# A two-step graph network kernel: the slots of step 0 in another order, and the test for ties behind the first replacement

## Chip, cores and metric

One core of one Trainium2 chip. The metric is device microseconds of one execution; lower is better. The kernel before has a median of 933.75 us over 3 runs (933.62 to 935.45).

## What is computed

N = 2048 nodes, 256 features, two steps. `h = relu(layernorm(x))`; S is the given 2048 x 2048 matrix plus the identity; Rf and Rb are S divided by its row sums and by its column sums. The parts of the reference that matter:

```
for s in range(2):
    A = _adj_from_feats(Xa, W1, W2, W3)     # softmax over logits, cut to the nucleus of 0.9
    Xf = Rf @ Xf
    Xb = Rb @ Xb
    Xa = A @ Xa
    Z = Z + (Xf @ U1[s] + Xb @ U2[s] + Xa @ U3[s])
Y = X + Z          # then a layernorm with gamma and beta, and x added
```

`_adj_from_feats` sorts each row of the logits, keeps the largest entries until their softmax mass reaches 0.9, and renormalises. Of equal values at the edge only as many as are needed are kept; these are the ties.

## The kernel before

The 2048 rows are 16 tiles of 128. Step 0 is one loop of 16 slots, step 1 another; between them lie the projections for step 1 and 16 rounds that multiply by the U matrices. Every engine has its own program, written out by hand, and the engines meet at semaphores only. What one slot n of step 0 does:

- TensorE (`tensor`, L829 to L849): `s_transposes(n, j)` (L753) turns a quarter of the S tile, four 128x128 blocks, into bank `trp[j % 2]`, for j = 0 to 3; `sh_products` (L763, L764) multiplies the turned tile with h in two halves, into `acc`; `logits(0, n+1)` (L721, L722) fills `lg`; for tile a = n-2, `turn_flags` (L740) turns a column of 128 flags into a row, `p_transposes` (L797) turns the masked row of probabilities quarter by quarter through the same two banks, and `ax_products` (L811) multiplies it with h into `ms`.
- ScalarE (L1048 to L1064): `copy_hi` (L1000) copies a turned quarter as `st_hi`, `exponentials` (L1007) computes e and its sum, `copy_pt` (L1033) empties the banks of turned probabilities, `row_sums` (L1027), and `relu_sum` (L1013) and `sign_sum` (L1021) measure the mass above a guessed threshold; `copy_out` (L1037) scales the finished product.
- VectorE (L1580 to L1592): `row_maximum` (L1319); `read_acc` (L1541, L1542); `read_flags` (L1468) takes the largest of the 128 flags; `split_lo` (L1324) subtracts `st_hi` from the turned quarter; `mask` loads the flag into a register and branches on it (L1476 to L1478), then zeroes e below the threshold `t_star` (L1491) and takes a reciprocal (L1493); `search` for tile n-1 is two `window_half` (L1336 and eight MAX8, L1339), `window_sums` (L1344 to L1346), four rounds of `window_ranks` (L1359 to L1364), and `window_end` (L1372 to L1376).
- POOL (L510 to L521): `judge` (L489 to L495) makes the flag after a search, `grow` (L433, L435), `square_guess` (L459 to L468) sets the search's threshold, `add_diagonal` (L420) adds the identity to the S tile, `first_guess` (L442 to L445) sets the threshold for the sums, `add_columns` (L425) is a DMA that accumulates the column sums.
- SP: `store_half` writes `st_hi` and `st_lo` to memory for step 1, `load_s` loads S tiles two slots ahead.

A quarter j >= 2 of S may be turned only when `split_lo` j-2 has emptied its bank; a quarter of the probabilities when the bank's last reader is done. `sh_products(n, 0)` waits for splits 0 and 1, `sh_products(n, 1)` for splits 2 and 3.

Ties: `flag` holds how many tied values a row must lose, or 1024 where the search failed. In step 0 none is removed unless a flag is set. In step 1 two rounds of eight are always removed: `cut_ties` (L1458 makes eight marks a round, L1462 is MATCH_REPLACE8 over the whole row). `open_mask` branches first, to `mend_..` if the flag is 17 or more (further rounds, or a new search); that code stands at the end of VectorE's program and branches back to `keep_..`.

Of the kernel before, what the change touches and what calls it, by code (L numbers as in the profile page):

```python
# [39 lines left out]
NT = N // P  # L40
# [67 lines left out]
def gnn_kernel(nc, x, adj, w1, w2, w3, u1, u2, u3, gamma, beta, out):  # L108
    ctx = ExitStack()
    with ctx:  # L110
# [270 lines left out]
        def _(pool):  # L381
# [128 lines left out]
            for n in range(-1, NT + 2):  # L510
                if live(n - 2):
                    judge(0, n - 2)
                if live(n):
                    grow(0, n)
                if live(n - 1):
                    square_guess(n - 1)
                if live(n + 1):
                    add_diagonal(n + 1)
                if live(n):
                    first_guess(0, n)  # L520
                    add_columns(n)  # L521
# [74 lines left out]
        def _(pe):  # L596
# [232 lines left out]
            for n in range(NT):  # L829
                a = n - 2  # L830
# [85 lines left out]
        def _(act):  # L916
# [131 lines left out]
            for n in range(NT):  # L1048
                a = n - 2
                if live(n - 3):  # L1050
                    copy_out(n - 3)
                for j in range(4):
                    copy_hi(n, j)
                exponentials(0, n)
                if live(a):
                    copy_pt(a, 0)
                    copy_pt(a, 1)
                row_sums(n)
                if live(a):
                    copy_pt(a, 2)  # L1060
                relu_sum(0, 0, n)
                if live(a):
                    copy_pt(a, 3)
                sign_sum(0, 0, n)  # L1064

# [164 lines left out]
        def _(dve):  # L1230
# [239 lines left out]
            before_mend, flag_of, replacements = {}, {}, {}  # L1470

            def open_mask(s, a):
                k, ga = a % NK, NT * s + a
                always = ALWAYS_CUT[s]
                dve.wait_ge(flag_read, ga + 1)
                flagged = V.value_load(worst[0:1, k:k + 1], min_val=0, max_val=2 * BAD)  # L1476
                before_mend[s, a], flag_of[s, a] = nc.cur_bb, flagged
                dve.br_cmp(flagged, 8 * always + 1, on_true=f"mend_{s}_{a}", on_false=f"keep_{s}_{a}", comp_op="IS_GE")  # L1478
                nc.switch_bb(f"keep_{s}_{a}")
                if always:  # L1480
                    replacements[s, a] = cut_ties(s, k, 0, always)
                    seq.step(next(replacements[s, a]))
                    seq.step(next(replacements[s, a]))
# [16 lines left out]
            def mend(s, a):  # L1500

                k, always = a % NK, ALWAYS_CUT[s]
                nc.switch_bb(f"mend_{s}_{a}", parent=before_mend[s, a])
                mended, flagged = nc.cur_bb, flag_of[s, a]
                dve.br_cmp(flagged, IS_BAD, on_true=f"retry_{s}_{a}", on_false=f"cut_{s}_{a}_{always}", comp_op="IS_GE")
                for i in range(always, max(ROUNDS)):
                    nc.switch_bb(f"cut_{s}_{a}_{i}")
                    for ins in cut_ties(s, k, i, i + 1):
# [212 lines left out]
```

## Time and profile before

| | us |
|---|---|
| median of 3 runs | 933.75 (933.62 to 935.45) |
| the profiled execution's own time | 932.75 |
| its span (first to last instruction) | 931.0 |
| TensorE busy | 824.2 (89%) |
| VectorE busy | 734.8 (79%) |
| ScalarE busy | 559.2 (60%) |
| POOL busy | 555.8 (60%) |

Mean granted clock of TensorE: 0.957 of full. The times of the rows below are counted from the span's start. Step 0's loop runs from about 41 to 359 us, the work between the steps to about 520 us, step 1's loop to about 923 us. A busy time is a sum over instructions; TensorE's matmuls overlap, so that the distance from one start to the next is shorter than the duration printed. An idle time in brackets stands before the instruction, with what ended it; "issue" means that nothing in the profile ended it.

### The profile page before, as it was taken

The numbers are of one execution on the slowest core, as the hardware profiler recorded it, in microseconds if no ns is written. First come the engines' busy times: TensorE is split into PE (matmuls) and PEld (weight loads), VectorE is DVE, ScalarE is ACT, GpSimd is POOL, SyncE is SP. The second block draws the span as 40 slices with busy tenths as digits, with TensorE's granted clock in tenths as the row PEclk, the third lists the DMA queues.
The fourth block names the chain that finished last, engine by engine and source line by source line (L and its number), as shares of the span: only waits on it lengthen the run. The fifth ranks groups of instructions, "written<-read, shape, count | busy, mean of one in ns | idle before, by whom it ended". The sixth has DMA issues, their size and how long they took to land. (4 is left out here: it accounts for less than half of the span.)

```text
span 931.0 us, 14258 instructions
## 1 busy us (share of the span) xinstructions
PE 824.2 (89%) x4326; PEld 691.5 (74%) x4326; DVE 734.8 (79%) x1972; ACT 559.2 (60%) x775; POOL 555.8 (60%) x1421
## 2 busy tenths in 40 slices
PE   5897999999999989989988898979869988879996
PEld 5775887778887777869878777768657776667775
DVE  6758899899999898625468888889699888878962
ACT  5474666656666655336866766777747776863122
POOL 4044455565455553126897888878858888886120
PEclk9887999999999999989999999989979999999998
DMA  5077667776777664000000422221202223420311
GB/s 190 2 245 219 202 219 201 221 232 181 202 227 205 215 192 114 1 1 1 1 1 1 182 91 92 91 92 52 106 27 91 90 91 100 184 91 18 130 74 52
DMA packets 25335, 110.01 MB, mean 118 GB/s; under 512 B 2976, under 2 KB 10912, under 8 KB 19104
## 3 DMA queue, kind: packets, MB, share of 16 engines
q1 hardware_dynamic: 22944, 92.23, 27.2%
q0 software_dynamic: 2304, 16.78, 9.3%
q8 instruction: 35, 0.57, 0.3%
q14 instruction: 52, 0.43, 0.2%
HBM read 73.35 MB, written 35.65 MB: 117 GB/s over the span
## 5 line engine op out<-in xcount | busy, mean ns | idle before, releaser
L1033 ACT COPY pt<-trp 128x512 f32<-128x512 f32 x128 | 72.0, 588 | 147.9 <-PE trp L797 144.0
L811 PE MATMUL ms<-xa,pt 128*128 128x256 f32 x512 | 128.7, 402 | 20.4 <-ACT pt L1033 20.0
L1013 ACT ACTIVATE junk<-e,tr 128x2048 fp8e4<-128x2048 f32 x64 | 128.1, 2002 | 24.6 <-POOL tr L311 16.2
L1021 ACT ACTIVATE junk<-e,tr 128x2048 fp8e4<-128x2048 f32 x64 | 128.3, 2004 | 3.7
L811 PEld LDWEIGHTS ms<-xa,pt 128*128 128x128 f32 x512 | 99.7, 203 | 37.2 <-issue 24.2
L811 PE MATMUL ms<-hy,pt 128*128 128x256 f32 x512 | 115.9, 379 | 0.8 <-ACT pt L1033 0.8
L1339 DVE MAX8 cand<-win 128x8 f32<-128x128 f32 x512 | 105.3, 280 | 2.2
L811 PEld LDWEIGHTS ms<-hy,pt 128*128 128x128 f32 x512 | 94.8, 190 | 13.4 <-issue 1.2
L763 PE MATMUL acc<-h_split,st_hi 128*128 128x512 f32 x256 | 96.6, 415 | 0.0
L797 PE MATMUL trp<-ident,e 128*128 128x128 f32 x512 | 73.0, 283 | 26.4 <-DVE p_inv L1493 26.3
L1336 DVE SCALAR_TENSOR_TENSOR win<-e,tr 128x1024 f32<-128x1024 f32 x64 | 82.7, 1292 | 15.2 <-POOL tr L311 13.7
L797 PEld LDWEIGHTS trp<-ident,e 128*128 128x128 f32 x512 | 63.1, 146 | 38.4 <-DVE p_inv L1493 30.3
L489 POOL TENSOR_SCALAR cut<-found 128x1 f32<-128x1 f32 x32 | 21.3, 666 | 115.8 <-DVE pick L1376 103.0
L1319 DVE TENSOR_REDUCE neg_max<-lg 128x1 f32<-128x2048 f32 x32 | 73.0, 2281 | 16.1 <-PE lg L722 16.1
L1462 DVE MATCH_REPLACE8 e<-ties,e 128x2048 f32<-128x2048 f32 x36 | 82.0, 2277 | 0.0
L1491 DVE SCALAR_TENSOR_TENSOR e<-e,t_star 128x2048 f32<-128x2048 f32 x32 | 75.3, 2354 | 7.5 <-issue 5.5
L764 PE MATMUL acc<-h_split,st_lo 128*128 128x256 f32 x256 | 73.0, 285 | 0.0
L1007 ACT ACTIVATE e<-lg,neg_max 128x2048 f32<-128x2048 f32 x32 | 63.2, 1976 | 8.9 <-DVE neg_max L1319 8.6
L1324 DVE TENSOR_TENSOR st_lo<-trp,st_hi 128x512 fp32r<-128x512 f32 x64 | 43.5, 686 | 20.5 <-ACT st_hi L1000 20.1
L763 PEld LDWEIGHTS acc<-h_split,st_hi 128*128 128x128 f32 x256 | 50.1, 196 | 10.4
L1000 ACT CAST st_hi<-trp 128x512 fp32r<-128x512 f32 x64 | 37.4, 586 | 32.9 <-PE trp L753 31.8
L721 PE MATMUL lg<-k_hi,q_both 128*128 128x512 f32 x128 | 53.4, 417 | 3.9 <-DVE k_lo L1273 2.3
(227 smaller groups left out, 2088.1 us busy)
## 6 DMA issues: line engine op xcount, KB each, us to landing
s_rows<-in_adj_dram SPq DMA_DIRECT2D x16, 1024.0 KB, 8.4
st_store<-st_hi SPq DMA_DIRECT2D x32, 512.0 KB, 3.1
st_store<-st_lo SPq DMA_DIRECT2D x32, 512.0 KB, 4.0
colacc<-in_adj_dram POOLq DMA_DIRECT2D x16, 1024.0 KB, 11.1
st_even<-st_store SPq DMA_DIRECT2D x8, 2048.0 KB, 7.8
st_odd<-st_store SPq DMA_DIRECT2D x8, 2048.0 KB, 8.0
x_in<-in_x_dram SPq DMA_DIRECT2D x4, 512.0 KB, 5.5
x_again<-in_x_dram SPq DMA_DIRECT2D x1, 2048.0 KB, 12.1
```

Of the source, the lines that this page charges most:

```text
L763: nc.tensor.matmul(acc[:, :], st_hi[:, half, b, :], h_split[:, j, :], start=(j == 0), stop=False)
L764: last = nc.tensor.matmul(acc[:, 0:D], st_lo[:, half, b, :], h_split[:, j, 0:D], start=False, stop=(j == NT - 1))
L797: last = nc.tensor.transpose(trp[j % 2][:, b * P:(b + 1) * P], e[:, a % NK, cols], ident[:, :])
L811: last = nc.tensor.matmul(ms[:, 0:D], pt[:, j % 2, b, :], rhs[:, i, :], start=(i == 0), stop=(i == NT - 1))
L1013: nc.scalar.activation(junk[:, :], e[:, k, :], ACT.Relu, bias=tr[:, k, 0:1], scale=-1.0, accum_out=gs[:, k, 0:1], saturate=False).then_inc ...
L1021: nc.scalar.activation(junk[:, :], e[:, k, :], ACT.Sign, bias=tr[:, k, 0:1], scale=-1.0, accum_out=gs[:, k, 1:2], saturate=False).then_inc ...
L1033: nc.scalar.copy(pt[:, j % 2, :, :], trp[j % 2][:, :]).then_inc(pt_copied, 1)
L1319: V.tensor_reduce(neg_max[:, k:k + 1], lg[:, :], AX_X, ALU.max, negate=True).then_inc(max_done, 1)
L1336: seq.step(V.scalar_tensor_tensor(win[:, :], part, tr[:, k, 0:1], part, ALU.is_lt, ALU.mult, accum_out=sc[:, 10 + h:11 + h]))
L1339: last = V.max(cand[:, h * NSEG // 2 + i, :], win[:, i * P:(i + 1) * P])
L1462: yield V.match_replace(row, ties[:, 8 * i:8 * i + 8], row, 0.0)
L1491: seq.step(V.scalar_tensor_tensor(e[:, k, :], e[:, k, :], t_star[:, k:k + 1], e[:, k, :], ALU.is_ge, ALU.mult, accum_out=p_sum[:, k:k + 1]))
```

## The change

Step 0's slots get another order on four engines. On TensorE the products of tile m-3 that were left over go to the start of slot m, among the first transposes of S; the flag is turned after all four; logits go ahead of the products with h. On VectorE the second half of the search and its ranks move from the end of slot n-1 to behind the row maximum of the next slot; the last split goes behind the mask, the first half of the search stays last. ScalarE's exponential comes first. On POOL the judge follows square_guess, and the diagonal goes last.

In step 1 VectorE now branches twice: ahead of the marks only to `retry_..` (a failed search), and after the first replacement has been issued to `mend_..` (17 or more ties). A drain stands at the head of `keep_..`.

```diff
 # POOL
-            for n in range(-1, NT + 2):
-                if live(n - 2):
-                    judge(0, n - 2)
-                if live(n):
-                    grow(0, n)
-                if live(n - 1):
-                    square_guess(n - 1)
-                if live(n + 1):
-                    add_diagonal(n + 1)
-                if live(n):
-                    first_guess(0, n)
-                    add_columns(n)
+            for m in range(-1, NT + 2):
+                if live(m):
+                    grow(0, m)
+                if live(m - 1):
+                    square_guess(m - 1)
+                if live(m - 2):
+                    judge(0, m - 2)
+                if live(m):
+                    first_guess(0, m)
+                    add_columns(m)
+                if live(m + 1):
+                    add_diagonal(m + 1)
 # TensorE
-                s_transposes(n, 0)
-                if live(a):
-                    turn_flags(0, a)
-                s_transposes(n, 1)
-                s_transposes(n, 2)
-                s_transposes(n, 3)
-                sh_products(n, 0)
-                if live(n + 1):
-                    logits(0, n + 1)
-                if live(a):
-                    p_transposes(0, a, 0, n)
-                    p_transposes(0, a, 1, n)
-                sh_products(n, 1)
-                if live(a):
-                    ax_products(0, a, 0)
-                    p_transposes(0, a, 2, None)
-                    p_transposes(0, a, 3, None)
-                    for j in range(1, 4):
-                        ax_products(0, a, j)
+            def first_products(a):
+                p_transposes(0, a, 2, None)
+                ax_products(0, a, 1)
+                p_transposes(0, a, 3, None)
+
+            for m in range(NT):
+                if live(m - 3):
+                    first_products(m - 3)
+                s_transposes(m, 0)
+                if live(m - 3):
+                    ax_products(0, m - 3, 2)
+                s_transposes(m, 1)
+                if live(m - 3):
+                    ax_products(0, m - 3, 3)
+                s_transposes(m, 2)
+                s_transposes(m, 3)
+                if live(m - 2):
+                    turn_flags(0, m - 2)
+                if live(m + 1):
+                    logits(0, m + 1)
+                sh_products(m, 0)
+                if live(m - 2):
+                    p_transposes(0, m - 2, 0, m)
+                    p_transposes(0, m - 2, 1, m)
+                sh_products(m, 1)
+                if live(m - 2):
+                    ax_products(0, m - 2, 0)
+            first_products(NT - 3)
+            ax_products(0, NT - 3, 2)
+            ax_products(0, NT - 3, 3)
 # ScalarE, the new order (the old one is L1048 to L1064)
+            for m in range(NT):
+                exponentials(0, m)
+                copy_hi(m, 0)
+                if live(m - 3):
+                    copy_pt(m - 3, 3)
+                copy_hi(m, 1)
+                if live(m - 3):
+                    copy_out(m - 3)
+                copy_hi(m, 2)
+                copy_hi(m, 3)
+                relu_sum(0, 0, m)
+                row_sums(m)
+                if live(m - 2):
+                    copy_pt(m - 2, 0)
+                    copy_pt(m - 2, 1)
+                sign_sum(0, 0, m)
+                if live(m - 2):
+                    copy_pt(m - 2, 2)
+            copy_pt(NT - 3, 3)
 # VectorE
-                if live(n - 1):
-                    read_acc(0, n - 1)
-                if live(n - 2):
-                    read_flags(0, n - 2)
-                for j in range(4):
-                    split_lo(n, j)
-                if live(n - 2):
-                    mask(0, n - 2)
-                if live(n - 1):
-                    search(0, n - 1)
+            def search_rest(a):
+                search_half(0, a, 1)
+                search_ranks(0, a)
+                search_end(0, a)
+
+            for m in range(NT):
+                if m:
+                    row_maximum(0, m)
+                if live(m - 2):
+                    search_rest(m - 2)
+                split_lo(m, 0)
+                split_lo(m, 1)
+                if live(m - 1):
+                    read_acc(0, m - 1)
+                split_lo(m, 2)
+                if live(m - 2):
+                    read_flags(0, m - 2)
+                    mask(0, m - 2)
+                split_lo(m, 3)
+                if live(m - 1):
+                    search_half(0, m - 1, 0)
+
+            search_rest(NT - 2)
 # VectorE, open_mask
-                dve.br_cmp(flagged, 8 * always + 1, on_true=f"mend_{s}_{a}", on_false=f"keep_{s}_{a}", comp_op="IS_GE")
-                nc.switch_bb(f"keep_{s}_{a}")
-                if always:
-                    replacements[s, a] = cut_ties(s, k, 0, always)
-                    seq.step(next(replacements[s, a]))
-                    seq.step(next(replacements[s, a]))
+                if not always:
+                    dve.br_cmp(flagged, 1, on_true=f"mend_{s}_{a}", on_false=f"keep_{s}_{a}", comp_op="IS_GE")
+                    nc.switch_bb(f"keep_{s}_{a}")
+                    return
+                dve.br_cmp(flagged, IS_BAD, on_true=f"retry_{s}_{a}", on_false=f"sure_{s}_{a}", comp_op="IS_GE")
+                nc.switch_bb(f"sure_{s}_{a}")
+                before_more[s, a] = nc.cur_bb
+                replacements[s, a] = cut_ties(s, k, 0, always)
+                seq.step(next(replacements[s, a]))
+                seq.mark(next(replacements[s, a]))
+                dve.br_cmp(flagged, 8 * always + 1, on_true=f"mend_{s}_{a}", on_false=f"keep_{s}_{a}", comp_op="IS_GE")
+                nc.switch_bb(f"keep_{s}_{a}")
+                V.drain()
 # VectorE, mend: the rounds no longer drain after a replacement, and retry goes back to sure_.. in step 1
-                    for ins in cut_ties(s, k, i, i + 1):
-                        drained(ins)
+                    parts = cut_ties(s, k, i, i + 1)
+                    drained(next(parts))
+                    next(parts)
+                    if not always:
+                        V.drain()
```

## Rows read from the trace of the kernel before

**Rows 1.** The page: busy time of each engine; the replacements (instructions | busy, mean ns).

```profile
PE 824.2 (89%) x4326; PEld 691.5 (74%) x4326; DVE 734.8 (79%) x1972; ACT 559.2 (60%) x775; POOL 555.8 (60%) x1421
...
L1462 DVE MATCH_REPLACE8 e<-ties,e 128x2048 f32<-128x2048 f32 x36 | 82.0, 2277 | 0.0
```

**Rows 2.** Windows: busy time of PE, PEld, DVE, ACT, POOL; clock, DMA share, GB/s.

```profile
120.00:140.00 20.00, 18.86 (x108) 15.88 (x107) 18.13 (x53) 12.81 (x17) 11.15 (x26) 1.00 0.64 199
```

**Rows 3.** VectorE's timeline, slots 4, 9 and 15: start, duration (us), instruction, [idle before].

```profile
118.39 2.29 DVE L1319 TENSOR_REDUCE neg_max<-lg 128x1 f32<-128x2048 f32 x1
...
218.37 2.29 DVE L1319 TENSOR_REDUCE neg_max<-lg 128x1 f32<-128x2048 f32 x1
...
221.56 0.67 DVE L1324 TENSOR_TENSOR st_lo<-trp,st_hi 128x512 fp32r<-128x512 f32 x1
...
223.66 0.69 DVE L1324 TENSOR_TENSOR st_lo<-trp,st_hi 128x512 fp32r<-128x512 f32 x1 [0.58 <-ACT st_hi L1000]
...
225.49 2.35 DVE L1491 SCALAR_TENSOR_TENSOR e<-e,t_star 128x2048 f32<-128x2048 f32 x1 [0.29 <-issue]
...
228.01 1.29 DVE L1336 SCALAR_TENSOR_TENSOR win<-e,tr 128x1024 f32<-128x1024 f32 x1
...
234.03 0.22 DVE L1344 TENSOR_SCALAR sc<-sc 128x1 f32<-128x1 f32 x1
...
238.31 2.29 DVE L1319 TENSOR_REDUCE neg_max<-lg 128x1 f32<-128x2048 f32 x1
...
338.59 2.29 DVE L1319 TENSOR_REDUCE neg_max<-lg 128x1 f32<-128x2048 f32 x1
...
341.78 1.28 DVE L1324 TENSOR_TENSOR st_lo<-trp,st_hi 128x512 fp32r<-128x512 f32 x2
```

**Rows 4.** TensorE's timeline in slot 9, one that waited, and three groups of products.

```profile
222.38 0.63 PE L753 MATMUL trp<-ident,s_rows 128*128 128x128 f32 x4 [0.64 <-DVE st_lo L1324]
...
234.70 5.35 PE L811 MATMUL ms<-hy,pt 128*128 128x256 f32 x24
```

**Rows 5.** The timeline of slot 2: TensorE's wait, VectorE's first split.

```profile
77.97 0.59 PE L740 MATMUL ms<-ident,flag 128*1 128x128 f32 x2 [5.92 <-POOL flag L495]
...
79.06 0.67 DVE L1324 TENSOR_TENSOR st_lo<-trp,st_hi 128x512 fp32r<-128x512 f32 x1
```

**Rows 6.** VectorE's timeline, mask of tile 15 of step 0.

```profile
387.76 2.35 DVE L1491 SCALAR_TENSOR_TENSOR e<-e,t_star 128x2048 f32<-128x2048 f32 x1 [0.75 <-DVE worst L1468]
```

**Rows 7.** POOL's timeline in slot 9.

```profile
220.12 0.30 POOL L495 TENSOR_SCALAR flag<-guess_pad,cut 128x1 f32<-128x1 f32 x1
...
225.63 2.34 POOL L468 TENSOR_SCALAR tr<-guess_pad 128x1 f32<-128x1 f32 x1
...
229.57 0.56 POOL L442 TENSOR_TENSOR guess_pad<-full,expo 128x1 f32<-128x1 f32 x1
...
230.49 0.24 POOL L444 TENSOR_SCALAR tr<-guess_pad 128x1 f32<-128x1 f32 x1
```

**Rows 8.** VectorE's timeline in step 1: marks of an unmended tile, and mended tiles.

```profile
675.02 0.29 DVE L1458 TENSOR_SCALAR ties<-count_up,cut,t_star 128x16 f32<-128x16 f32 x1 [5.15 <-issue]
...
746.67 0.32 DVE L1458 TENSOR_SCALAR ties<-count_up,cut,t_star 128x16 f32<-128x16 f32 x1
...
769.40 2.27 DVE L1319 TENSOR_REDUCE neg_max<-lg 128x1 f32<-128x2048 f32 x1
...
773.01 0.29 DVE L1458 TENSOR_SCALAR ties<-count_up,cut,t_star 128x8 f32<-128x8 f32 x1 [1.34 <-issue]
...
776.12 0.29 DVE L1458 TENSOR_SCALAR ties<-count_up,cut,t_star 128x16 f32<-128x16 f32 x1 [0.38 <-issue]
...
824.80 0.29 DVE L1458 TENSOR_SCALAR ties<-count_up,cut,t_star 128x8 f32<-128x8 f32 x1 [3.63 <-issue]
```

More of the change, by code:

```diff
@@ L1047, in _ @@
             copy_means(0)
[L1048 to L1051, printed above, removed]
-                for j in range(4):
[L1053 to L1064, printed above, removed]
+            for m in range(NT):
[17 more added lines that the diff above has]
+            copy_pt(NT - 3, 3)
             copy_out(NT - 3)
@@ L1468, in read_flags @@
                 V.tensor_reduce(worst[0:1, k:k + 1], row, AX_X, ALU.max).then_inc(flag_read, 1)
-            before_mend, flag_of, replacements = {}, {}, {}
+            before_mend, before_more, flag_of, replacements = {}, {}, {}, {}
             def open_mask(s, a):
@@ L1502, in mend @@
                 k, always = a % NK, ALWAYS_CUT[s]
-                nc.switch_bb(f"mend_{s}_{a}", parent=before_mend[s, a])
+                nc.switch_bb(f"mend_{s}_{a}", parent=before_more[s, a] if always else before_mend[s, a])
                 mended, flagged = nc.cur_bb, flag_of[s, a]
-                dve.br_cmp(flagged, IS_BAD, on_true=f"retry_{s}_{a}", on_false=f"cut_{s}_{a}_{always}", comp_op="IS_GE")
+                if not always:
+                    dve.br_cmp(flagged, IS_BAD, on_true=f"retry_{s}_{a}", on_false=f"cut_{s}_{a}_0", comp_op="IS_GE")
+                    nc.switch_bb(f"cut_{s}_{a}_0")
                 for i in range(always, max(ROUNDS)):
-                    nc.switch_bb(f"cut_{s}_{a}_{i}")
-                    for ins in cut_ties(s, k, i, i + 1):
-                        drained(ins)
+                    if i > always:
+                        nc.switch_bb(f"cut_{s}_{a}_{i}")
+                    parts = cut_ties(s, k, i, i + 1)
+                    drained(next(parts))
+                    next(parts)
+                    if not always:
+                        V.drain()
                     if i + 1 < max(ROUNDS):
@@ L1513, in mend @@
                         dve.br(f"keep_{s}_{a}")
-                nc.switch_bb(f"retry_{s}_{a}", parent=mended)
+                nc.switch_bb(f"retry_{s}_{a}", parent=before_mend[s, a] if always else mended)
                 if s == 0:
@@ L1529, in mend @@
                         drained(V.memset(cut[:, k:k + 1], 0.0))
-                for ins in cut_ties(s, k, always, max(ROUNDS)):
-                    drained(ins)
-                dve.br(f"keep_{s}_{a}")
+                if always:
+                    dve.br(f"sure_{s}_{a}")
+                else:
+                    for ins in cut_ties(s, k, 0, max(ROUNDS)):
+                        drained(ins)
+                    dve.br(f"keep_{s}_{a}")
             def read_acc(s, u):
@@ L1579, in _ @@
             split_h(12, 16)
-            for n in range(NT):
-                if n:
-                    row_maximum(0, n)
-                if live(n - 1):
-                    read_acc(0, n - 1)
-                if live(n - 2):
-                    read_flags(0, n - 2)
-                for j in range(4):
-                    split_lo(n, j)
-                if live(n - 2):
-                    mask(0, n - 2)
-                if live(n - 1):
-                    search(0, n - 1)
+            def search_rest(a):
[19 more added lines that the diff above has]
+            search_rest(NT - 2)
             read_acc(0, NT - 1)
```

2 lines of the change are left out of this document (removed).

## The prediction

> **What bounds the kernel now.** I read the page's engine line first [rows 1]: TensorE 89% busy, VectorE 79%. Neither says which wait matters, so I went to the windows: an inner slot of step 0 lasts 20 us, and in it TensorE is busy 18.86 us and VectorE 18.13 us [rows 2]. Both are nearly full, and both are in the loop. From slot 4's row maximum to slot 15's, 11 slots take 338.59 - 118.39 = 220.2 us, 20.0 us each [rows 3].
>
> VectorE's instructions of one slot in order [rows 3] show where its 1.2 us of idleness lie: all between the first split of a transposed block and the mask. Two of four blocks fit into the two banks; blocks 2 and 3 can be transposed only once splits 0 and 1 have emptied the banks, then ScalarE copies, then VectorE subtracts, and VectorE has nothing else queued there (0.58 us before the third). TensorE stands still in the same place, 0.64 us of it before quarter 2 [rows 4], 1.14 us a slot in all (20.0 - 18.86). So the two engines wait for each other in a chain of short steps, in every slot. The fill has one large hole, 5.92 us of TensorE waiting for slot 2's flag [rows 5]. In step 1 the chain that ended last passes mostly through waits and VectorE's mask; what matters there for this change are the tests for ties [rows 8].
>
> **Step 0, VectorE.** Old slot, start to start, from rows 3 and my cuts:
> - row maximum, reading of the accumulator and of the flags, to the first split: 221.56 - 218.37 = 3.19 us, the flags 0.19 of it;
> - first split to mask 225.49 - 221.56 = 3.93;
> - mask and reciprocal 228.01 - 225.49 = 2.52;
> - two halves of the search 234.03 - 228.01 = 6.02; sums, ranks, end 238.31 - 234.03 = 4.28. Together 19.94.
>
> New slot: 3.00 (the 3.19 without the flags: some 2.2 for the maximum and 0.8 for read_acc), 2.52, 6.02 and 4.28 stay, 15.82. The splits no longer wait: search_rest (7.3 us) stands between row maximum and first split, so blocks 0 and 1 are ready long before; between split 1 and split 2 comes read_acc (0.8). Two splits back to back take 1.28 us less their overlap, 0.61 each (the last row of [rows 3]), four 2.44. Split 2 is ready 2.10 us after the start of split 0 (223.66 - 221.56, the same chain), and reached after 0.61 + 0.61 + 0.80 = 2.02: wait 0.1. What gets worse is the test for ties. Now its register load runs beside the last split and shows 0.29 us; in the new order read_flags stands directly ahead of the mask, as at step 0's end, where reduce to mask costs 0.27 + 0.75 = 1.02 [rows 6] instead of 0.19 + 0.29. Sum 15.82 + 2.44 + 0.10 + 1.02 = 19.38, less about 0.05 where the next row maximum needn't wait for the last MAX8: 19.35, or **0.65 us less per slot**. Below this it can't go by much (19.2); above, it ends at 20.0 if the waits all come back.
>
> **Step 0, TensorE.** Its work stays. 18.86 us busy, plus what the new order leaves: 0.15 between transposes 2 and 3 (split 1 starts 0.61 after split 0; a group of four shows 0.63 with its tail [rows 4]), and some 0.35 for the flag. The flag: POOL's judge takes 220.12 + 0.30 - 218.37 = 2.05 us from the end of the search [rows 7], and the new order gives it splits 0 and 1, read_acc and split 2 as cover (2.7 us); the turned flag is there at about 2.7. If that cover were gone the judge would cost up to 2.05. So TensorE needs 19.2 to 19.4 us: the two engines come out nearly equal, and I take 19.35 for the pair. The products of tile m-3 now lie between transposes 0, 1 and 2, where TensorE would otherwise stand idle during search_rest.
>
> The other queues. By the same schedule ScalarE has 12.8 us of work [rows 2] in 19.35; its exponential waits for copy 2 of tile m-2 and starts about 2 us later than its maximum allows, costing nothing, since hi 0 and hi 1 still have some 3 us before split 0. SP: half 1's store moves behind the mask, the load of S tile m+2 still waits for row_sums(m), and lands about 10 us ahead of its diagonal. POOL: the diagonal and the accumulating DMA go last, 8 us ahead of use. All hidden.
>
> **Fill and end.** Slot 2's first split stands at 79.06 now [rows 5]. Tile 0's whole search, 10.3 us, ends at 79.06 - 3.19 = 75.87, so it begins at 65.6. Newly it begins some 0.8 us later, an estimate, since the exponential (2.0 us) goes ahead of slot 0's copies and is only partly hidden: half 0 ends at 69.4, and 2.2 for row maximum 2 plus 7.3 for the rest give 78.9, the same. TensorE still waits there about 6 us, and I expect the same low-clock stretch behind it. From there to slot 4's first split (118.39 + 3.19 = 121.58) it takes 42.5 us now; newly 2 x 19.35 plus 1.6 for the slower TensorE, 40.3: 2.2 less. Then 11 slots x 0.65 = 7.2. At the end the flag of tile 14 comes some 0.4 us later, measured from slot 15's first split. Step 0: -2.2 - 7.2 + 0.4 = **-9.0 us** (bounds: 0 and -12).
>
> **Step 1, the test moved.** An unmended tile: the test for 17 runs beside row maximum (746.67 follows without a gap) [rows 8]. Newly the second test runs beside the first MATCH_REPLACE8 (2.28 us) and a drain stands behind it; drains behind that operation ended with it, so 0.05 us each, 0.8 for all 16 if none is hidden; I take zero.
> A mended tile ([rows 1] count 36 replacements where 32 are fixed: four of them) jumps to far code. From the row maximum's end (771.67) 1.34 us pass until its first instruction, then its replacement, then 0.38 us for the way back [rows 8]. How long the code takes to come shows at tile 14, which has no row maximum beside it: 3.63 us, less 0.75 for the test [rows 6], 2.9. Newly the marks (0.43) and the first replacement (2.28, to 2.71 after the maximum) run meanwhile: the code is there at 0.45 + 2.9 + 0.1 = 3.45, so 0.75 shows instead of 1.34, and the mend's own replacement then hides the way back. Gain 0.6 + 0.4 = 1.0 for this tile and the same for the first mended one. One tile waited 5.15 us on its way back (at 675 us); 2.3 are hidden, 3.0 with the rest. At tile 14, 0.7 shows instead of 2.9: 2.3 with little on the way back. Sum 7.3. The time to fetch varies from tile to tile, and a part may be given back to POOL's chain, so I take **-6.5** (bounds 0 and -9).
>
> The Trainium skill ("Runtime: NRT & Kernel Launch", Instruction fetch mechanics) says that a taken branch to code outside the resident pages stalls for a fetch. By that the way back, a taken branch too, would cost as much as the way out each time; the rows show 0.4 us for three of four, and I go by them.
>
> **Sum.** 932.75 (the profiled execution's own time; span 931.0) - 9.0 - 6.5 = 917.25; the median of the runs shown is 1.0 above that execution: **918.3**.
>
> **Rivals.**
> 1. *The pair hands its gain back (chance 0.27).* Flag test plus a late flag: if split 2 and the flag each come 0.2 us late and TensorE's fill is longer, a slot takes 19.8 to 19.9, step 0 gives 2 us, and step 1 some 5: 926. For it: TensorE and VectorE are within 0.2 us of each other, and each cross wait adds to both. Against: every such wait was longer before.
> 2. *First guess caught behind the mask, slower (0.08).* In rows 7 a POOL instruction on one column, like the 0.24 us one below it, takes 2.34 where it starts inside the mask's 2.35. Newly first_guess follows the judge and must write its threshold before the mask starts. Flag end to threshold: 0.2 + 230.49 + 0.24 - 229.57 = 1.37 us; flag end to mask: 0.65 + 1.02 = 1.67. Margin 0.3 us. From the point where first_guess starts 0.3 us later, its last operation waits for the mask and then for the next window pass, until 8.1 us after split 0; relu and row sums (4.2 us together by the same schedule, an estimate) end at 12.4, and tile m-2's first copy at 13.0. Its products must begin 11.5 us after split 0: from there four groups of eight products (5.35 us for 24 [rows 4]) and four groups of transposes, 8.7 us, lead to the next slot's transposes 2 at 20.2. So 1.5 us late, 20.85 a slot, +9.4 for step 0 and nothing from the fill, less 6.5: 933.75 + 9.4 + 0.4 - 6.5 = 937.
> The Trainium skill's page "SBUF — State Buffer" (SBUF: two separate sides) calls the port pair that VectorE and POOL share an exclusive lock, held by whichever starts first. By that VectorE's mask would also wait for a POOL operation already under way, here the diagonal, moved next to the mask; that would add up to 0.45 us a slot, 5 us in all. The mask's rows show 2.35 us beside POOL work, so I leave it out of the sum and in the range.
> 3. *No visible change (0.05).* Step 0's slot is held at 20.0 by something that no row shows, and mends gain little.
>
> **Chances.** Forecast 0.60 (range of its own 913 to 922), rival 1 0.27, rival 2 0.08, rival 3 0.05. A tenth of rival 1 and part of rival 3 fall within 0.2% (1.9 us), which is about what a measurement can tell from no change. Faster 0.86, same 0.05, slower 0.09. Range 911 to 928: it takes in the step-0 bound of -12 with step 1 at -9, and rival 1.
>
> **What would show it.** Right: row maxima of slots 4 to 15 19.2 to 19.5 us apart; no wait before splits 1 and 3 and under 0.2 before split 2; 0.75 us idle between flag reading and mask; TensorE's wait ahead of transposes 2; gaps before a mended tile's marks under 1 us. Wrong: a wait for POOL's threshold before ScalarE's relu sums that ends with the mask, or slots over 19.8.

## The result

The changed kernel takes 923.82 us (median of 4 runs, 921.35 to 927.07); the kernel before, run beside it, 933.68 us. Ratio 0.9906, 95% interval 0.9881 to 0.9932: 1% faster. A second comparison of 6 against 11 runs gave 923.74 against 933.38 us, ratio 0.9895 [0.9864, 0.9926]. Ratios and intervals here and below are taken over all fast runs, so that they differ a little from the quotient of the medians, and one run of the kernel before, of 1632.23 us, was slow and is left out of the ratio. The forecast was 918.3, with a range of 911 to 928. The sign and the range hold. The forecast's own range of 913 to 922 does not, and the terms did not come out as written: step 0, which should have given 9 us, lost 3.4.

### The profile page after: what moved, and what is told of

The parts are those of the page before. It is cut to its first block, busy times and chain, and to the rows that moved or that the text cites. A ratio compares the mean times of both kernels' runs of the same rounds, so it can differ in the third digit from the quotient of the medians.

```text
span 925.3 us, 14269 instructions
## 1 busy us (share of the span) xinstructions
PE 827.1 (89%) x4326; PEld 690.3 (75%) x4326; DVE 734.3 (79%) x1972; ACT 563.0 (61%) x775; POOL 551.3 (60%) x1421
## 4 chain that ended last, share of the span: by engine, by line
POOL 15%; DVE 13%; PE 9%; issue 7%; ACT 5%; DVEq 1%; POOLq 0%; ACTq 0%
PE ms L812 5%; DVE e L1473 4%; ACT junk L1023 2%; POOL lo L301 2%; POOL hi L303 2%; DVE cand L1350 2%; DVE win L1347 1%; DVE e L1509 1%; POOL guess_pad L415 1%; DVE top L1370 1%; DVE cand L1375 1%; POOL tr L311 1%; PE trp L798 1%; POOL guess_pad L292 1%; PE acc L778 1%
## 5 line engine op out<-in xcount | busy, mean ns | idle before, releaser
L812 PE MATMUL ms<-xa,pt 128*128 128x256 f32 x512 | 130.9, 407 | 22.0 <-ACT pt L1043 21.8
L812 PE MATMUL ms<-hy,pt 128*128 128x256 f32 x512 | 120.4, 379 | 0.8 <-ACT pt L1043 0.8
L812 PEld LDWEIGHTS ms<-hy,pt 128*128 128x128 f32 x512 | 92.7, 190 | 12.0 <-issue 1.2
L1509 DVE SCALAR_TENSOR_TENSOR e<-e,t_star 128x2048 f32<-128x2048 f32 x32 | 78.1, 2441 | 21.5 <-issue 19.5
L433 POOL TENSOR_SCALAR guess_pad<-neg_max,pre_guess 128x1 f32<-128x1 f32 x32 | 21.9, 684 | 118.5 <-issue 85.2
L764 PE MATMUL acc<-h_split,st_hi 128*128 128x512 f32 x256 | 91.9, 399 | 0.0
L798 PE MATMUL trp<-ident,e 128*128 128x128 f32 x512 | 77.5, 282 | 15.1 <-DVE p_inv L1511 14.7
L1330 DVE TENSOR_REDUCE neg_max<-lg 128x1 f32<-128x2048 f32 x32 | 73.1, 2284 | 13.3 <-PE lg L723 12.8
L754 PE MATMUL trp<-ident,s_rows 128*128 128x128 f32 x256 | 40.5, 290 | 22.9 <-DVE st_lo L1335 22.9
L722 PE MATMUL lg<-k_hi,q_both 128*128 128x512 f32 x128 | 55.4, 433 | 3.9 <-DVE k_lo L1284 2.3
L489 POOL TENSOR_SCALAR cut<-found 128x1 f32<-128x1 f32 x32 | 26.3, 823 | 50.5 <-issue 40.2
```

Of the source, the lines that this page charges most:

```text
L764: nc.tensor.matmul(acc[:, :], st_hi[:, half, b, :], h_split[:, j, :], start=(j == 0), stop=False)
L798: last = nc.tensor.transpose(trp[j % 2][:, b * P:(b + 1) * P], e[:, a % NK, cols], ident[:, :])
L812: last = nc.tensor.matmul(ms[:, 0:D], pt[:, j % 2, b, :], rhs[:, i, :], start=(i == 0), stop=(i == NT - 1))
L1330: V.tensor_reduce(neg_max[:, k:k + 1], lg[:, :], AX_X, ALU.max, negate=True).then_inc(max_done, 1)
L1509: seq.step(V.scalar_tensor_tensor(e[:, k, :], e[:, k, :], t_star[:, k:k + 1], e[:, k, :], ALU.is_ge, ALU.mult, accum_out=p_sum[:, k:k + 1]))
```

## The profile after

The page's engine line and the replacements, as in [rows 1]; the count of replacements and their mean are the same.

```profile
PE 827.1 (89%) x4326; PEld 690.3 (75%) x4326; DVE 734.3 (79%) x1972; ACT 563.0 (61%) x775; POOL 551.3 (60%) x1421
...
L1473 DVE MATCH_REPLACE8 e<-ties,e 128x2048 f32<-128x2048 f32 x36 | 81.9, 2276 | 0.0
```

The windows, to be read with [rows 2]: two inner windows of step 0.

```profile
120.00:140.00 20.00, 18.86 (x108) 15.59 (x107) 18.03 (x52) 13.12 (x17) 10.44 (x25) 1.00 0.76 211
200.00:220.00 20.00, 18.86 (x107) 15.58 (x106) 17.99 (x53) 12.98 (x18) 10.34 (x25) 1.00 0.74 211
```

TensorE is busy 18.86 us in 20, to the hundredth what it was. With a slot of 19.35 us it would show 19.5. So the slot has not become shorter, and VectorE's timeline of slot 9 says where it is held. This answers to [rows 3]: start, duration, instruction, [idle before].

```profile
211.96 2.29 DVE L1330 TENSOR_REDUCE neg_max<-lg 128x1 f32<-128x2048 f32 x1
214.17 1.27 DVE L1347 SCALAR_TENSOR_TENSOR win<-e,tr 128x1024 f32<-128x1024 f32 x1
...
221.45 1.28 DVE L1335 TENSOR_TENSOR st_lo<-trp,st_hi 128x512 fp32r<-128x512 f32 x2
...
223.56 0.69 DVE L1335 TENSOR_TENSOR st_lo<-trp,st_hi 128x512 fp32r<-128x512 f32 x1
224.17 0.27 DVE L1479 TENSOR_REDUCE worst<-ms 1x1 int32<-1x128 f32 x1
225.79 2.58 DVE L1509 SCALAR_TENSOR_TENSOR e<-e,t_star 128x2048 f32<-128x2048 f32 x1 [1.35 <-issue]
...
228.50 0.67 DVE L1335 TENSOR_TENSOR st_lo<-trp,st_hi 128x512 fp32r<-128x512 f32 x1
229.09 1.28 DVE L1347 SCALAR_TENSOR_TENSOR win<-e,tr 128x1024 f32<-128x1024 f32 x1
...
232.09 2.29 DVE L1330 TENSOR_REDUCE neg_max<-lg 128x1 f32<-128x2048 f32 x1
```

From maximum to maximum 20.13 us. Laid beside the prediction's sum:

| stretch | foreseen | measured |
|---|---|---|
| maximum, second half, ranks | 2.2 + 7.3 | 221.45 - 211.96 = 9.49 |
| splits 0, 1, read_acc, split 2 | 0.61 x 3 + 0.80 + 0.10 | 224.17 - 221.45 = 2.72 |
| flag reduce to mask | 1.02 | 225.79 - 224.17 = **1.62** |
| mask and reciprocal | 2.52 | 228.50 - 225.79 = **2.71** |
| split 3, first half | 0.61 + 3.01, less 0.05 | 232.09 - 228.50 = 3.59 |

The waits between the splits are gone as foreseen. Two things came instead: 0.60 us before the mask, and a mask of 2.58 us where it took 2.35. In the trace's record of the sequencer, which the timeline does not print, the register load of the flag lasts 0.91 us in this slot. In the same slot of the kernel before, beside the last split, it was 0.57 (0.57 to 0.76 in the slots from 3 on), and at the end of step 0, on which the prediction's 1.02 rested [rows 6], it is 0.31 in both kernels. One slot (the twelfth) takes 20.71: its load lasts 1.12, and the register instruction behind it starts 0.4 us late. In 9 of the 11 distances from slot 4 to slot 15 the figure is 20.12 or 20.13; with the two longer ones the mean is 20.20.

TensorE, POOL, and the ends of step 0, to be read with [rows 4 to 7]: TensorE's wait ahead of transposes 2, POOL's first guess and diagonal in slot 9; then VectorE's first splits of slots 2, 4 and 15, and the mask of tile 15.

```profile
222.28 1.23 PE L754 MATMUL trp<-ident,s_rows 128*128 128x128 f32 x8 [1.02 <-DVE st_lo L1335]
```

```profile
224.54 0.24 POOL L444 TENSOR_SCALAR tr<-guess_pad 128x1 f32<-128x1 f32 x1
...
226.34 2.35 POOL L420 TENSOR_TENSOR s_rows<-s_rows,ident 128x128 f32<-128x128 f32 x1
```

```profile
79.83 1.28 DVE L1335 TENSOR_TENSOR st_lo<-trp,st_hi 128x512 fp32r<-128x512 f32 x2
...
120.66 1.28 DVE L1335 TENSOR_TENSOR st_lo<-trp,st_hi 128x512 fp32r<-128x512 f32 x2
...
342.80 1.28 DVE L1335 TENSOR_TENSOR st_lo<-trp,st_hi 128x512 fp32r<-128x512 f32 x2
...
391.15 2.35 DVE L1509 SCALAR_TENSOR_TENSOR e<-e,t_star 128x2048 f32<-128x2048 f32 x1 [0.75 <-DVE worst L1479]
```

TensorE's idleness now lies ahead of transposes 2, because it waits for a VectorE that comes late. The first guess is written at 224.78, 1.0 us ahead of the mask. The diagonal starts 0.55 us inside the mask, and takes 2.35 us.

Step 1: the marks of an unmended tile and the seams of the four mended ones, to be read with [rows 8].

```profile
618.95 0.29 DVE L1469 TENSOR_SCALAR ties<-count_up,cut,t_star 128x8 f32<-128x8 f32 x1 [0.47 <-issue]
...
669.60 0.29 DVE L1469 TENSOR_SCALAR ties<-count_up,cut,t_star 128x8 f32<-128x8 f32 x1 [0.59 <-issue]
...
742.42 2.28 DVE L1473 MATCH_REPLACE8 e<-ties,e 128x2048 f32<-128x2048 f32 x1
744.78 0.09 DVE L1473 MATCH_VALUE_LOAD e<-ties,e 128x8 f32 x1
...
770.37 0.29 DVE L1469 TENSOR_SCALAR ties<-count_up,cut,t_star 128x8 f32<-128x8 f32 x1 [0.77 <-issue]
...
770.81 2.28 DVE L1473 MATCH_REPLACE8 e<-ties,e 128x2048 f32<-128x2048 f32 x1
773.16 0.09 DVE L1473 MATCH_VALUE_LOAD e<-ties,e 128x8 f32 x1
...
822.68 0.29 DVE L1469 TENSOR_SCALAR ties<-count_up,cut,t_star 128x8 f32<-128x8 f32 x1 [0.56 <-issue]
```

An unmended tile pays 0.05 us for the drain and the second test: from the first replacement to the next value load 2.36 us pass (742.42 to 744.78), where the kernel before needs 2.31, in the rows below. Over the ten unmended tiles from tile 2 on that is 0.5 us; the prediction worked out the 0.05 and took zero. The extra branch costs a mended tile 0.47 to 0.77 us, and the way back is hidden behind the mend's replacement (770.81 to 773.16, 2.35 us).

```profile
640.18 2.28 DVE L1462 MATCH_REPLACE8 e<-ties,e 128x2048 f32<-128x2048 f32 x1
642.49 0.09 DVE L1462 MATCH_VALUE_LOAD e<-ties,e 128x8 f32 x1
```

The mended tiles are 4, 6, 10 and 12. The last of them, whose marks stand beside no row maximum, is the one that the prediction calls tile 14. The groups of marks of step 1 say the same in one row each; the last figures are the idle time before them. First the kernel before, then the changed one.

```profile
L1458 DVE TENSOR_SCALAR ties<-count_up,cut,t_star 128x16 f32<-128x16 f32 (+1 forms) x19 | 5.7, 299 | 17.3 <-issue 15.0 <-DVE worst L1468 2.3
```

```profile
L1469 DVE TENSOR_SCALAR ties<-count_up,cut,t_star 128x16 f32<-128x16 f32 (+1 forms) x19 | 5.7, 300 | 5.9 <-DVE worst L1479 3.1 <-issue 2.9
```

**Where the time went, by stretches.** The marks are VectorE's first split of slots 2, 4 and 15, the mask of tile 15 of step 0, and the end of the span. Lengths in us, one profiled execution each. "Order" stands for the new slots, "test" for the moved test; both are in the changed kernel. The last column is how long TensorE's granted clock is at half (1.2 of 2.4 GHz) in the stretch that starts near 380 us; "low clock" means that throughout.

| kernel | start to split, slot 2 | to slot 4 | to slot 15 | to mask 15 | to the end | clock low |
|---|---|---|---|---|---|---|
| before | 79.1 | 42.5 | 220.2 | 46.0 | 543.2 | 3.4 |
| changed | 79.8 | 40.8 | 222.1 | 48.4 | 534.1 | 6.8 |
| changed, second execution | 79.5 | 41.4 | 222.3 | 48.3 | 534.7 | 6.8 |
| test only | 78.6 | 42.0 | 220.2 | 45.6 | 534.1 | 3.4 |
| test only, second | 75.5 | 42.4 | 220.2 | 45.9 | 532.7 | 3.4 |
| order only | 80.5 | 40.8 | 222.1 | 48.4 | 537.5 | 6.8 |

Before to changed, from the unrounded marks: +0.8, -1.7, +1.9, +2.4, -9.1, together -5.7, which is the difference of the spans (925.3 - 931.0).

## The experiments

**1. The moved test alone, and the order alone.** The first kernel is the one before with only `open_mask` and `mend` of the change; the second is the changed kernel with those two functions as they were.

```diff
 # test only: the kernel before, and
-                dve.br_cmp(flagged, 8 * always + 1, on_true=f"mend_{s}_{a}", on_false=f"keep_{s}_{a}", comp_op="IS_GE")
+                dve.br_cmp(flagged, IS_BAD, on_true=f"retry_{s}_{a}", on_false=f"sure_{s}_{a}", comp_op="IS_GE")
...
+                seq.mark(next(replacements[s, a]))
+                dve.br_cmp(flagged, 8 * always + 1, on_true=f"mend_{s}_{a}", on_false=f"keep_{s}_{a}", comp_op="IS_GE")
```

> The kernel before with the moved test alone; step 0 keeps the old order. Theory A (by the two traces: the new order of step 0 loses some 3 us, from slot 15 to the mask of tile 15, and the whole gain is the test's): 921 to 923 us, about 12 us under the kernel before, and at or below the changed kernel. Rival B (my prediction's split: the order brings 9, the test 6.5): 927 us. Either way the four mended tiles need 8.3 to 9.6 us from the end of their row maximum (or flag reading) to the mask, instead of 9.6 to 16.5, and step 0's slots are 20.0 us apart.

> The changed kernel with the old test for ties in step 1: only the order of step 0 is new. Theory A: 936 to 937 us, 2 to 4 us slower than the kernel before, slots 20.1 us apart, mask 2.58 us and register load 0.9 us in them. Rival B (my prediction): 924.7 us. A third view, that one mended tile's long way back (5.15 us) is an accident of the layout and not of the test: then this kernel may lose it too, and comes out near 930.

The test alone takes 918.38 us (6 runs, 915.21 to 922.27) against 931.44, ratio 0.9860 [0.9833, 0.9886]; the order alone 930.38 (927.47 to 933.01) against the same, ratio 0.9980 [0.9961, 0.9998]. So the test carries the gain and more. It did better than expected (921 to 923); of its 13 us the profiles show 9.1 and 10.5 in step 1 (543.2 against 534.1 and 532.7), and the rest was not traced to a place. The order alone was expected at 936 to 937, which was a miss; the third view, with 930, came true. It comes out even or slightly ahead, though by the table its step 0 ends 4.0 us later (1.4 at the start, 2.6 from slot 2 to mask 15: 311.3 against 308.7). What paid for that is in step 1, whose instructions are the same as before: 537.5 against 543.2. The trace shows where. The second mended tile of the kernel before waited 5.15 us on its way back [rows 8]; here it waits 0.39.

```profile
672.29 0.29 DVE L1469 TENSOR_SCALAR ties<-count_up,cut,t_star 128x16 f32<-128x16 f32 x1 [0.39 <-issue]
```

**2. Is that wait a property of the kernel before, or of one execution?** The kernel before once more, and the kernel before with 48 drains on VectorE ahead of step 1's first row maximum, which shift all later code.

```diff
+            for _ in range(48):
+                V.drain()
             row_maximum(1, 0)
```

> The kernel before once more, for its trace. If the long waits of the mended tile at 662 us (1.94 and 5.15 us) belong to the program, they are there again; if they are chance, they are gone or elsewhere, and a part of the difference between the two profiled executions, up to 7 us, is not the change's.

> The kernel before with 48 drains on VectorE ahead of step 1's first row maximum, which do nothing but shift all later code of VectorE. Theory (the 5.15 us way back and the 1.94 us ahead of the replacement of the tile mended at 662 us come from where that code lies, since the kernel before showed them in both of its traces and the kernel with the new order and the old test did not show 5 us): they are gone or at another tile, and the period from that row maximum to the next is 27 to 28 us instead of 32.6 to 34.3. Rival (they belong to the old test wherever the code lies): unchanged. The drains themselves cost under 2 us in a stretch where VectorE waits for TensorE.

The repeat waits again in the same place: 933.65 us, and this row.

```profile
673.46 0.29 DVE L1458 TENSOR_SCALAR ties<-count_up,cut,t_star 128x16 f32<-128x16 f32 x1 [3.66 <-issue]
```

The padded kernel takes 934.05 us, no less. Its second mended tile comes back after 0.39 us, but the fourth now waits both ways:

```profile
668.53 0.29 DVE L1458 TENSOR_SCALAR ties<-count_up,cut,t_star 128x16 f32<-128x16 f32 x1 [0.39 <-issue]
...
821.16 0.29 DVE L1458 TENSOR_SCALAR ties<-count_up,cut,t_star 128x8 f32<-128x8 f32 x1 [3.69 <-issue]
823.63 2.28 DVE L1462 MATCH_REPLACE8 e<-ties,e 128x2048 f32<-128x2048 f32 x1
...
829.02 0.29 DVE L1458 TENSOR_SCALAR ties<-count_up,cut,t_star 128x16 f32<-128x16 f32 x1 [3.11 <-issue]
```

There are also 2.47 us from the marks' start to the replacement's, where 0.45 is usual, as in the waiting tile of the kernel before. So with this code one mended tile in four meets a long wait, the same one in both traces of the kernel before and another one with the padding: which one depends on where the code lies. That the padding did not remove the time was a miss for the reading that the wait is an accident to be got rid of by shifting. From the end of the row maximum (for tile 12, of the flag's reduce) to the mask the four mended tiles take 47.8 and 46.1 us in the two traces of the kernel before, 46.1 with the padding, and 41.0 with the order alone, where none of the four waits long.

**3. What holds the register load?** The changed kernel, with the stores of the S tiles 1 to 15 cut to 128 of 2048 columns; step 1 reads tile 0's instead. It leaves out storing the transposed S.

```diff
+                    if u:
+                        src = part[:, half, :, :].rearrange("p b i -> p (b i)").bitcast(F32)[:, 0:64]
+                        sp.dma_start(st_store[u, :, m, 64 * half:64 * half + 64], src).then_inc(st_stored[half], 16)
+                        continue
...
-                             st_store[u].rearrange("p m n -> p (m n)")).then_inc(st_loaded[u % 2], 16)
+                             st_store[0].rearrange("p m n -> p (m n)")).then_inc(st_loaded[u % 2], 16)
```

> The changed kernel with the stores of S tiles 1 to 15 cut to 128 of 2048 columns; step 1 reads tile 0's for every tile, so this leaves out the storing of the turned S and its result is not the reference's. Theory (the flag's register load, 0.91 us in the changed kernel's slots, 0.61 before, 0.31 where no DMA runs, is held up by the stores that run beside it): the load takes 0.3 to 0.4 us and the slot 19.6 us. Rival (it is held up by VectorE's own work or by the order of the instructions): the load stays at 0.9 us and the slot at 20.1 us.

One run, 912.61 us. Its slots are 19.29 us, and VectorE's timeline shows both of the lost terms back; below it a window of 20 us, with the DMA share (0.47, against 0.74) and GB/s last.

```profile
215.62 0.27 DVE L1483 TENSOR_REDUCE worst<-ms 1x1 int32<-1x128 f32 x1
216.64 2.35 DVE L1513 SCALAR_TENSOR_TENSOR e<-e,t_star 128x2048 f32<-128x2048 f32 x1 [0.75 <-DVE worst L1483]
```

```profile
217.80 1.51 POOL L424 TENSOR_TENSOR s_rows<-s_rows,ident 128x128 f32<-128x128 f32 x1
```

```profile
200.00:220.00 20.00, 19.48 (x112) 16.41 (x111) 18.59 (x54) 13.74 (x18) 9.64 (x26) 1.00 0.47 115
```

Reduce to mask is 1.02 us, the figure of [rows 6]; the register load lasts 0.30 to 0.33 us from slot 3 on (0.55 in slot 2). So the load is long because of the stores' traffic. Busy DMA engines alone don't do it: in the changed kernel the load of slot 9 (0.91 us, at 224.48) and that of tile 14 behind the loop (0.31 us, at 363.37) both have the 16 engines full, the first with stores, the second with the loading of the U matrices in packets of 1 KB. The windows around the two:

```profile
224.00:225.00 1.00, 1.00 (x5) 0.82 (x6) 0.44 (x2) 0.31 (x2) 0.74 (x4) 1.00 1.05 401
363.00:364.00 1.00, 1.00 (x9) 0.80 (x8) 0.28 (x1) 0.36 (x1) 0.00 (x0) 1.00 1.01 354
```

Whether it is the direction of the stores or the size of their packets (4 KB) was not tried. The diagonal starts 1.16 us inside the mask here and no longer lengthens it. The slot was expected at 19.6 and is the one of the prediction (19.35) within 0.06, which leaves nothing else of size to explain.

**4. The diagonal, and the split as cover for the load.** Three versions of the changed kernel: the diagonal ahead of the judge; the last split between the reading of the flags and the mask; and both.

```diff
 # diagonal early
                     square_guess(m - 1)
+                if live(m + 1):
+                    add_diagonal(m + 1)
                 if live(m - 2):
...
-                if live(m + 1):
-                    add_diagonal(m + 1)
 # split between
                     read_flags(0, m - 2)
-                    mask(0, m - 2)
                 split_lo(m, 3)
+                if live(m - 2):
+                    mask(0, m - 2)
```

> The changed kernel with add_diagonal back ahead of the judge on POOL. Theory (the 2.58 us that the mask takes in slots 2 to 14, against 2.35 in slot 15, where no diagonal is added, come from the diagonal that starts inside it): the mask takes 2.35 us in every slot, and slots are 19.9 us apart instead of 20.13. Rival (the accumulating DMA's issue, 0.97 us on POOL, which also runs there, does it): the mask stays at 2.58 us. A risk of its own: the diagonal takes up to 1.6 us beside the search's passes and may push the judge and the first guess back, up to the point where a guess is caught behind the mask; then slots are over 20.5 us.

> The changed kernel with split 3 between the flag reading and the mask, so that the register load runs beside it. Theory (the exposed register load is the largest part of what my sum missed, 0.91 us long and 1.35 us with the branch, against 0.75 assumed): slots 19.5 us apart, step 0 some 7 us shorter, the kernel at 0.981 to 0.985 of the kernel before, about 915 to 917 us. Rival (TensorE, 18.9 us busy in a slot, holds the pair near 20.1 whatever VectorE saves): slots over 19.9 us, nothing gained over the changed kernel (0.99).

> Split 3 between flag reading and mask, and the diagonal ahead of the judge. By the theory that both costs add: slots 19.3 us apart, as with the small stores, ratio to the kernel before 0.978 to 0.982, 912 to 915 us. If TensorE is the bound: as the kernel with split 3 moved alone.

The diagonal early: slots of 19.89 us, 0.24 less, and 920.73 us in one run; about 3 us of its distance to the changed kernel's profiled execution stand ahead of slot 2, where 6.8 us of low clock take the place of 17.1. The mask is back at 2.35 in every slot and POOL's addition takes 0.46 us, with the load as long as before. The issue of the accumulating DMA still runs beside the mask, so the rival is out.

```profile
223.22 2.35 DVE L1509 SCALAR_TENSOR_TENSOR e<-e,t_star 128x2048 f32<-128x2048 f32 x1 [1.38 <-issue]
```

```profile
217.92 0.46 POOL L420 TENSOR_TENSOR s_rows<-s_rows,ident 128x128 f32<-128x128 f32 x1 [0.46 <-DMA s_rows<-in_adj_dram]
```

The split between: slots of 19.53 us, 0.60 less, and **915.39 us** (6 runs, 914.10 to 919.74) against 932.08, ratio 0.9835 [0.9803, 0.9867]. It is faster than the kernel before and than the changed one.

```profile
217.00 0.27 DVE L1479 TENSOR_REDUCE worst<-ms 1x1 int32<-1x128 f32 x1
217.19 0.67 DVE L1335 TENSOR_TENSOR st_lo<-trp,st_hi 128x512 fp32r<-128x512 f32 x1
218.61 2.58 DVE L1509 SCALAR_TENSOR_TENSOR e<-e,t_star 128x2048 f32<-128x2048 f32 x1 [0.75 <-issue]
```

The load still lasts 0.91 us, but 0.6 of it now lies beside a split that had to be done anyway. Both together: slots of 19.29 us, the sum of the two gains, yet 916.03 us (913.56 to 917.57), ratio 0.9838 [0.9805, 0.9871], the same as the split alone, and not the 912 to 915 expected. The slots' 11 x 0.24 = 2.6 us do not show in the medians. In the two profiles slots 4 to 15 take 215.1 and 212.8 us, but slots 2 to 4 take 39.6 and 41.7, and the stretch behind slot 15 46.1 and 47.8, each with a differently placed stretch of low clock. The profiled execution of the split alone (919.74) is also the slowest of its six, with 20.5 us of low clock from 396 us on. Whether that is so in every execution, two profiles can't say; this stays open.

**5. Does the order cost time, given the test?** The changed kernel and the test alone, once more, on one chip.

> The changed kernel itself, once more, beside the kernel before and the kernel with the moved test alone on one chip. Theory (the new order of step 0 costs time: its slot is 20.13 us against 20.02, its fill and end were 3.4 us later together): 922 to 926 us, 3 to 5 us above the test alone. Rival (the order costs nothing, the first comparison only met a slower run): within 1.5 us of the test alone.

> The kernel before with the moved test alone, once more on the chip of the changed kernel. Theory: 917 to 921 us as the first time, ratio to before 0.984 to 0.988, and 3 to 5 us under the changed kernel. Rival: both of this call alike, within 1.5 us.

923.74 us (920.89 to 928.01) and 919.00 us (916.82 to 922.34), ratios 0.9895 [0.9864, 0.9926] and 0.9857 [0.9824, 0.9891]. The intervals overlap a little, but the gap of 4.7 us has the sign and size that the first comparisons gave (923.82 and 918.38), and in the table the order's stretches from slot 2 to mask 15 are 311.3 and 312.0 against 307.8 and 308.5 us: 3.5 more.

## Why the prediction came out as it did

*Step 0's slot (foreseen -7.2 us, measured +1.9): wrong.* The step that failed is the one that took reduce to mask from the end of step 0 [rows 6], where no store is in flight, and set it into slots in which stores run beside it. The load costs 0.91 us there, not 0.31, and that is 0.60 of the miss of 0.78 a slot. The remaining 0.19 is the diagonal's, put next to the mask. The prediction had that as up to 0.45 us and left it out of the sum because the mask's rows showed 2.35 beside POOL work; that POOL work was one column wide. The rest of the sum held: splits back to back, hardly a wait before split 2 (2.72 us for the stretch, 2.73 foreseen), maximum and search. Of the prediction's signs, the one for wrong (slots over 19.8) came true.

The Trainium skill ("SBUF — State Buffer", SBUF: two separate sides) has the pair of ports as an exclusive lock of whichever starts first. By that the diagonal should wait for the mask, and it does: 0.46 us ahead of the mask, 2.35 when it starts 0.55 us inside it, 1.51 when it starts 1.16 us inside. By that the mask, which started first, should be untouched. It isn't in the first case (2.58) and is in the second (2.35). The stores, which are small in the second case, don't make the whole difference: with full stores, in slot 3, the diagonal starts 0.37, 0.32 and 0.35 us inside the mask in the changed kernel, the order alone and the split between, and the mask lasts 2.40, 2.35 and 2.38. Nor does the first to start always win: in slot 2 of the changed kernel the diagonal starts 0.10 us ahead of the mask and takes 2.90 us, the mask 2.50 (times on POOL are rough). The runs don't say why.

*Fill (foreseen -2.2): 1.7 came between slots 2 and 4, in part by luck.* The slots were 0.78 us too long here as well, 1.6 in two; but the 1.6 us set aside for the slower TensorE came to 0.6 (40.8 less two slots of 20.13), and the two errors nearly cancel. The start was said to stay at 78.9 and stands at 79.8; between kernels with the same 17.1 us of low clock at the start it is 79.1 to 79.3 before and 79.5 to 80.5 with the new order.

*End (foreseen +0.4): +2.4, mis-sized.* The low-clock stretch near 380 us lasts 6.8 instead of 3.4 us. The windows 380 to 385 and 385 to 390 of the changed kernel have a granted clock of 0.50 and 0.85, where the kernel before has 0.69 and 1.00. All kernels with the new order as it stands show 6.8, and those with the test only 3.4. The same stretch of the variants fits: with 3.4 us of low clock it is 46.1 us (split between) and 47.1 (diagonal early), with 6.8 it is 47.8 (both) and 47.7 (small stores). So a part of the 2.4 goes with the clock; what keeps it low for longer the runs don't show.

```profile
380.00:385.00 5.00, 5.00 (x21) 4.51 (x21) 2.10 (x1) 1.17 (x2) 3.42 (x5) 0.50 0.01 3
385.00:390.00 5.00, 4.95 (x24) 3.65 (x22) 1.49 (x4) 1.75 (x5) 0.00 (x0) 0.85 0.00 0
```

*Step 1 (foreseen -6.5): right in mechanism, too small.* It gave 9.1 us. From row maximum's end (for tile 12, from the start of the flag's reduce) to the mask, the four mended tiles went from 9.84, 16.48, 9.56 and 12.15 us to 8.26, 8.42, 8.59 and 9.50. That is 1.6, 8.1, 1.0 and 2.7, 13.3 in all, against the worked 7.3. The largest error is the tile with the long wait: not only its 5.15 us went, but also 2 us between its marks and its replacement that the prediction had not looked at. It also supposed that part of the long way back would stay; none did. Of the 13.3 us some 4 did not reach the end. At tile 12 the flag came 19.4 us behind tile 11's mask instead of 16.9, beside 6.8 us of low clock from 806 us on, which this execution of the kernel before did not have there. Its repeat did, from 810 us on, and had 19.1 us: so these 2.5 us are of the execution and not of the change. The unmended tiles' 0.05 each make 0.5; where the other 1.2 went wasn't found. The table's "test only, second", with 3.4 us of low clock at that place, has 27.2 us between those two masks; the first, with 6.8, has 29.0.

The cited rule of the Trainium skill ("Runtime: NRT & Kernel Launch", Instruction fetch mechanics), that every taken branch to code outside the resident pages waits for a fetch, was set against rows with 0.4 us on three ways back of four. Experiment 2 shows that both occur, and that the place of the code decides it: 0.39 and 3.11 us in one kernel. In the changed kernel a wait of up to 2.28 us there would be hidden behind the mend's replacement.

*The rivals.* Rival 1 (926 us, the pair hands its gain back) is nearer in time than the forecast. Its flag test did cost more, but the flag and split 2, on which it also rested, did not come late: the judge and the turned flag were covered. Rival 2 did not occur: the first guess had 1.0 us to spare, more than the 0.3 worked out, since the mask itself came later. Rival 3 has one half right: the slot stayed at 20 us, held by the register load, which no row of the kernel before shows by itself. Its other half, that mends gain little, did not occur.

*The sum.* Step 0 came out 12.4 us worse than written (+3.4 for -9.0) and step 1 2.6 us better (-9.1 for -6.5): 9.8 us in the profiled executions, 927.07 against the 917.25 worked out. The medians are 5.5 apart, because the profiled execution of the kernel before was 1.0 us under its median and that of the changed kernel 3.3 over. The range held the time although its largest term was wrong: it had room for a step 0 that gives nothing, and step 1 gave more than it was worked out to. That the two errors met with opposite signs is luck.

## What to carry to other kernels

The price of a short step depends on what runs beside it: take it from a row in the same surroundings, not from the quiet end of a loop. A load of a register from memory, followed by a branch, wants an instruction of its engine between the producer and the use, and behind a full-width pass the way to rare code costs little (0.47 to 0.77 us here) and the way back nothing. When a change has two parts, time each alone: here one part made 13 us, the other gave back 4 to 5, and the total would have let both pass.

## What the runs showed of the hardware

- VectorE's register load lasted 0.31 us with no stores or small ones in flight, also where other traffic filled the 16 DMA engines; 0.57 to 0.76 beside the stores in the slots of the kernel before and 0.88 to 0.94 in those of the changed one. The longest were 1.12, in the changed kernel's twelfth slot, and 1.15, in slot 2 of the kernel before. What sets the steps between these was not tried.
- A 128x128 addition on POOL lasted 0.46 us ahead of the mask and 2.35 inside it. Started 0.55 us inside, it lengthened the mask by 0.23 us; started 0.32 to 0.37 us inside, by 0.05 at most.
- Jumps to the far code cost 0.4 to 5.2 us. One of four mended tiles waited 7 to 9 us in all on its three seams, in each of three profiles of the old test's code; 48 instructions of padding moved that to another tile. With the new slot order in place of the padding, the long wait did not show (one profile).
- Stretches of low clock of 3.4, 6.8, 13.7 and 17.1 us differ between executions of one kernel: the start of the test-only kernel up to slot 2 took 78.6 and 75.5 us with 13.7 and 6.8 us of low clock.
